# Attention probabilities turned by VectorE and SBUF-to-SBUF DMAs instead of TensorE, one pair later

## The chip, the core and the metric

The kernel runs on one core of one Trainium2 chip. The metric is the device time of one execution in microseconds (us), median of several runs. TensorE (PE) does the matrix products, VectorE (DVE) and ScalarE (ACT) the elementwise work, GpSimd (POOL) and SyncE (SP) issue DMAs; SP's queue carries all weights.

## What is computed

One layer over 384 nodes with 1024 features, all in float32: graph attention with 16 heads and an edge mask, a linear-attention mixer, and a mixture of 8 experts. The change touches the graph attention and the start of what follows it:

```python
q = x @ wq.T + bq                      # k, v alike; x is 384 x 1024, H = 16, D = 64
q2 = (q @ wiq.T + biq).reshape(N, H, D).transpose(1, 0, 2)      # k2, v2 alike
scores = jnp.einsum('hnd,hmd->hnm', q2, k2) * scale + mask[None]
attn = jax.nn.softmax(scores, axis=-1)
out = jnp.einsum('hnm,hmd->hnd', attn, v2)
out = out.transpose(1, 0, 2).reshape(N, OUT_F)
return out @ wo.T + bo
...
x = x + _L0_gnn_ref(xn, ...) + _L0_mix_ref(xn[None], ...)[0]
```

After this come a layer norm, the routing of each node to one of 8 experts, and the experts' two products.

## The kernel before

Each engine has a program of its own, written out by hand; semaphores order them, and nothing is scheduled by a planner. Weights come as quarters of 128 x 1024 on SP's queue into a ring of four slots (`raw`). A quarter is split by ScalarE (hi part) and VectorE (lo part) into `wsp` (`prep`), and a product then runs in three passes over the hi and lo parts (`PASSES`), 24 TensorE products of 384 columns for a feature quarter (`feature_major`). Results lie in the banks of `ps` and are taken out by ScalarE and VectorE (`acc_part`: hi part, then lo part); `acc_free` says that a bank is free.

The attention runs over eight pairs of heads. A round `pair(p)` on TensorE projects q and then k of pair p, and between the k products transposes the probabilities of pair p-1 (nine blocks of 128 x 128 for each head, `transpose_probs`), then multiplies them with v (`attend(p - 1)`) and makes the scores of pair p (`score`, 18 products in three passes). VectorE adds the mask and takes the maxima (`maxima`), ScalarE takes exponentials and sums (`exps`), VectorE divides (`normalise`), ScalarE copies the transposed probabilities out of `ps` (`pt_part`). In the same rounds both split the next two quarters, and VectorE does the statistics and the scaling of the mixer's rows (`residual_statistics`, `scaled`) one row block at a time.

After the last scores TensorE multiplies the attention output with `wo` (`project(h, t, j)`: half h of the columns, row block t, quarter j; `project_all(j)` is h = 0 for all t, 18 products of 512 columns). Its first products write banks that held the last scores, so they wait for `maxima` (`scores_read`). VectorE adds each finished row block to the residual (`projected`), and `transpose_x2(t)` turns the centred rows for the routing. SP then loads the expert blocks (`load_block`) into 30 places, each as soon as it is free.

Line 1633 of the profile is `feature_major`, 1812 `transpose_probs`, 1822 `attend`, 1831 `score`, 1862 `project`, 1885 `transpose_x2`, 1785 the mixer's last product ahead of the loop; on VectorE 1273 is `maxima`, 1285 `normalise`, 1010 the lo split, 1022 `acc_part`, 1028 and 1030 statistics, 1303 `scaled`, 1340 and 1367 the row work after `project`.

Of the kernel before, what the change touches and what calls it, by code (L numbers as in the profile page):

```python
# [25 lines left out]
P = 128  # L26
# [47 lines left out]
QE = 8  # L74
ACCS = 2 * KT + NT + 3 * KT + 2 + 2 * FHT + 3 * (PAIRS - 1) + 1
# [7 lines left out]
U_X, U_H, U_V, UNITS = 30, 19, 18, 36  # L83
# [77 lines left out]
def graph_layer(nc, x, rowb, cols, consts, later, src_rows, dst_rows, src_cols, dst_cols, type_cols,  # L161
                type_weights, w_stream, w_experts, switch_w, b12, out):
    with ExitStack() as ctx:
# [24 lines left out]
        with nc.sbuf_tensor("probs_t", [P, 2, NT, N], F32) as probs_t:  # L188
            pass
# [10 lines left out]
        with nc.sbuf_tensor("edges_a", [P, 2, N], I32) as edges_a:  # L200
            pass
        qp = sb("qp", [P, 2, N], F32R)
        with nc.sbuf_tensor("edges_b", [P, 2, N], I32) as edges_b:
            pass
# [54 lines left out]
        probs = work[:].rearrange("p (s t n) -> p s t n", s=2, t=NT)  # L259
# [53 lines left out]
        s_ready, s_max, s_exp, s_norm = sem("s_ready"), sem("s_max"), sem("s_exp"), sem("s_norm")  # L313
        pt_ready, pt_out = sem("pt_ready"), sem("pt_out")
# [30 lines left out]
        block = ctx.enter_context(nc.Block(no_gpsimd_drain=True))  # L345

# [77 lines left out]
        def _(sp):  # L424
# [49 lines left out]

            for b in range(3):
                load_block(b)
            for j in range(RING):
                sp.wait_ge(w_lo, Q_WO + j + 1)
                load_block(3 + j)
# [197 lines left out]
        def _(act):  # L677
# [110 lines left out]
            acc_part(qp[:, 0, :], everyone, bias[:, B_IQ:B_IQ + 1])  # L788
            acc_part(kp[:, 0, :], everyone, bias[:, B_IK:B_IK + 1])
# [68 lines left out]
            def pair(p):  # L858

                exps(0)  # L860
# [11 lines left out]
            for p in range(1, PAIRS):  # L872
                pair(p)
# [1374 lines left out]
```

## Time and profile before

| what | us |
|---|---|
| median of 3 runs | 572.39 (571.92 to 573.86) |
| span of the profiled execution | 571.5 |
| TensorE busy in it | 547.2 (96%) |
| VectorE busy | 342.9 (60%) |
| ScalarE busy | 232.5 (41%) |
| GpSimd busy | 147.4 (26%) |
| attention loop, first scores to start of the output projection | about 335 to 436.6 |
| expert products | about 495 to 560 |

The profile is of one execution; its own time is the span, from the first to the last instruction. A busy TensorE is not TensorE at its peak, and its matrix products are pipelined, so that the chain of waits (where each piece ends when the next begins) gives the better duration of a group.

### The profile page before, as it was taken

The page shows a single profiled execution, that of the slowest core. Times are in us where ns is not written, and L with a number is a line of the kernel's source. Part 1 is how long each engine was busy: PE and PEld are TensorE (multiplying, and loading weights), DVE is VectorE, ACT ScalarE, POOL GpSimd, SP SyncE. Part 2 cuts the span into 40 slices and gives each one's busy share as a digit, 9 for nine tenths or more (in the row PEclk, how much of TensorE's full clock was granted, in tenths as well). Part 3 has the DMA queues.
Part 4 walks back from the last instruction along what each step waited for, and adds up shares of the span by engine and source line. Part 5 has one row for each costly group of instructions (what it writes and reads, how often), then busy time and mean ns, then how long its engine had stood idle before and what let it go on. Part 6 is the DMA issues. An engine that isn't in the chain of part 4 may idle for free.

```text
span 571.5 us, 8211 instructions
## 1 busy us (share of the span) xinstructions
PE 547.2 (96%) x3015; PEld 456.8 (80%) x3015; DVE 342.9 (60%) x703; ACT 232.5 (41%) x378; POOL 147.4 (26%) x161
## 2 busy tenths in 40 slices
PE   3989999999999999999999999999999998999995
PEld 3989998898999999998889888888887786633342
DVE  6679888961866545784315387777776777300124
ACT  3645564410133334373235256676767614320000
POOL 5625666770346430000440000010100211000020
PEclk9989999998999999999999999999999999999999
DMA  8656657640064364363299412243449889199963
GB/s 305 225 138 170 164 153 217 201 150 1 0 190 132 130 231 142 115 217 110 76 269 261 149 38 75 75 116 106 116 140 333 263 333 360 52 396 404 413 216 113
DMA packets 33782, 104.26 MB, mean 182 GB/s; under 512 B 5424, under 2 KB 9712, under 8 KB 33744
## 3 DMA queue, kind: packets, MB, share of 16 engines
q1 hardware_dynamic: 28224, 89.95, 45.7%
q0 software_dynamic: 5376, 13.29, 9.0%
q10 hardware_dynamic: 144, 0.52, 0.3%
q8 instruction: 22, 0.36, 0.2%
q14 instruction: 16, 0.13, 0.1%
HBM read 96.58 MB, written 5.60 MB: 179 GB/s over the span
## 4 chain that ended last, share of the span: by engine, by line
PE 83%; DVE 8%; ACT 2%; issue 2%; DMA 2%; POOL 1%; DVEq 0%; ACTq 0%
PE ps L1633 37%; PE ps L2027 9%; PE ps L1862 6%; PE ps L1647 6%; PE ps L1747 6%; PE ps L1822 3%; PE ps L1812 3%; PE ps L1717 2%; PE ps L1698 2%; PE ps L1785 2%; PE ps L1831 2%; PE ps L1973 2%; DVE wsp L1010 1%; DMA tw<-in_type_weights 1%; PE ps L2075 1%
## 5 line engine op out<-in xcount | busy, mean ns | idle before, releaser
L1633 PE MATMUL ps<-big,wsp 128*128 128x384 f32 x1392 | 250.7, 338 | 3.9 <-DVE wsp L1010 3.4
L1633 PEld LDWEIGHTS ps<-big,wsp 128*128 128x128 f32 x1392 | 241.7, 189 | 7.9 <-issue 5.5
L1010 DVE TENSOR_TENSOR wsp<-raw,wsp 128x1024 fp32r<-128x1024 f32 (+1 forms) x86 | 105.4, 1235 | 43.6 <-ACT wsp L689 31.8
L689 ACT ACTIVATE wsp<-raw 128x1024 fp32r<-128x1024 f32 x76 | 79.0, 1053 | 33.1 <-PE ps L1785 10.1
L598 POOL DMA_INDIRECT edge_table<-ef,eidx x48 | 57.1, 1189 | 32.8 <-DMA edge_table<-ef,eidx 21.3
L697 ACT ACTIVATE big<-ps,bias 128x384 f32 (+1 forms) x32 | 18.6, 582 | 94.8 <-PE ps L1633 80.1
L1022 DVE SCALAR_TENSOR_TENSOR big<-ps,bias,big 128x384 f32 (+1 forms) x32 | 19.8, 617 | 42.8 <-ACT big L697 42.1
L837 ACT ACTIVATE work<-work,snm 128x384 f32<-128x384 f32 x48 | 28.9, 605 | 19.9 <-DVE snm L1279 19.9
L2027 PE MATMUL ps<-blocks 128*64 128x512 f32 x160 | 36.5, 598 | 0.1
L1647 PE MATMUL ps<-wsp,big 128*128 128x512 f32 x144 | 33.0, 390 | 0.0
L1747 PE MATMUL ps<-wsp,big 128*128 128x512 f32 x144 | 32.8, 389 | 0.0
L1647 PEld LDWEIGHTS ps<-wsp,big 128*128 128x128 f32 x144 | 26.9, 188 | 5.8 <-DVE wsp L1010 0.3
L1747 PEld LDWEIGHTS ps<-wsp,big 128*128 128x128 f32 x144 | 27.0, 188 | 5.6
L1273 DVE CUSTOM_DVE_ANT_0 work<-ps,maskb 128x384 f32<-128x384 f32 x48 | 24.1, 553 | 3.9 <-issue 3.9
L2027 PEld LDWEIGHTS ps<-blocks 128*64 128x64 f32 x160 | 10.6, 136 | 19.6 <-issue 19.0
L1087 DVE SCALAR_TENSOR_TENSOR work<-codes,ef,maskb 128x384 f32<-128x384 int32 (+2 forms) x48 | 25.4, 578 | 0.0
L554 POOL TENSOR_SCALAR rs<-mv 128x1 f32<-128x1 f32 x12 | 6.2, 516 | 70.3 <-DVE mv L1030 43.0
L1540 DVE COPY maskb<-ps 128x512 f32<-128x512 f32 x4 | 2.8, 691 | 33.2 <-PE ps L2027 33.2
L635 POOL DMA_DIRECT2D tok<-rowbuf x3 | 2.8, 935 | 76.7 <-ACT tok L855 76.7
L845 ACT ACTIVATE probs_t<-ps 128x1152 f32<-128x1152 f32 x16 | 18.0, 1124 | 3.8 <-PE ps L1812 3.8
L1812 PE MATMUL ps<-cst,work 128*128 128x128 f32 x144 | 18.4, 273 | 0.1
L1862 PE MATMUL ps<-wsp,big 128*128 128x512 f32 x72 | 17.3, 394 | 0.8 <-DVE smx L1273 0.8
(265 smaller groups left out, 706.2 us busy)
## 6 DMA issues: line engine op xcount, KB each, us to landing
raw<-in_w_stream SPq DMA_DIRECT2D x85, 512.0 KB, 3.6
blocks<-in_w_experts SPq DMA_DIRECT2D x64, 512.0 KB, 8.7
rowbuf<-in_rowb POOLq DMA_DIRECT2D x6, 512.0 KB, 6.7
raw_x<-in_w_stream SPq DMA_DIRECT2D x4, 512.0 KB, 5.9
slot_y<-rowbuf POOLq DMA_DIRECT2D x7, 256.0 KB, 6.0
tok<-in_x SPq DMA_DIRECT2D x3, 512.0 KB, 4.2
edges_a<-in_src_rows SPq DMA_DIRECT2D x8, 192.0 KB, 4.1
edges_a<-in_dst_rows SPq DMA_DIRECT2D x8, 192.0 KB, 5.3
```

Source lines behind the costliest of these rows:

```text
L598: pool.indirect_dma_start(out=table, out_offset=bass.IndirectOffsetOnAxis(ap=eidx[:, c:c + 1], axis=0), in_=ef[:, 3, c:c + 1], in_offset=N ...
L689: nc.scalar.activation(w_split(slot if into is None else into, 0), raw[:, slot, :], ACT.Copy)\
L837: nc.scalar.activation(probs[:, s, t, :], probs[:, s, t, :], ACT.Exp, bias=snm[:, s, t:t + 1], scale=DH ** -0.5, accum_out=ssum[:, s, t:t ...
L1010: return nc.vector.tensor_tensor(dst, value, hi.bitcast(F32), ALU.subtract)
L1087: ins = nc.vector.scalar_tensor_tensor(out=into[k], in0=codes[buf][:, k * P:N], scalar=ef[:, 0, bass.ds(c + k, 1)], in1=maskb[:, k, k * P: ...
L1273: ins = nc.vector.tensor_tensor_reduce(out=probs[:, s, t, :], in0=ps[:, 2 + 3 * s + t, 0:N], in1=maskb[:, t, :], scale=1.0, scalar=3.0 * N ...
L1633: ins = nc.tensor.matmul(ps[:, bank, 0:N], w_split(slot, a)[:, k * P:(k + 1) * P], moving[:, b, k, :], start=(k == 0 and n == 0), stop=(k ...
L1647: ins = nc.tensor.matmul(ps[:, banks + t, :], stationary[:, b, k, t * P:(t + 1) * P], wsp[:, a, slot, kk * HALF:(kk + 1) * HALF], start=(k ...
L1747: ins = nc.tensor.matmul(ps[:, v_bank(group) + t, :].rearrange("p (c n) -> p c n", n=P), feat[3][:, b, k, t * P:(t + 1) * P], v_chunk_of(a ...
L1812: ins = nc.tensor.transpose(ps[:, b + mt, t * P:(t + 1) * P], probs[:, s, t, mt * P:(mt + 1) * P], ident)
L1862: ins = nc.tensor.matmul(ps[:, 2 + 3 * h + t, :], feat[0][:, b, k, t * P:(t + 1) * P], split_of(slot_of(Q_WO + h * RING + j), a)[:, kk * H ...
L2027: ins = nc.tensor.matmul(ps[s * SLOT:(s + 1) * SLOT, bank, :], stationary(k, s), rows[s][:, kk * HALF:(kk + 1) * HALF], start=False, stop= ...
```

## The change

The 16 sets of nine transposes leave TensorE. The probabilities of a pair are kept in one of three buffers (`turns`), laid out in four chunks of the key axis. VectorE transposes them in blocks of 32 x 32 in place (`turn_blocks`, one instruction for each head over 128 x 1152 values), and SP then exchanges the blocks between groups of 32 partitions with 16 DMAs a pair (`move`, 32 x 576 values each) into another of the buffers; these stand on SP's queue between the weight loads. The v projection reads its moving operand in a matching order (`by_quads`), and `attend` reads the exchanged buffer in runs of 32.

`attend(p)` stands two rounds after the scores of p rather than one, and q of pair p+1 is projected a round earlier, the first q ahead of the first scores. q and k are kept as plain float32 rows, taken out by ScalarE alone (`row_part`), and a score is one product in plain float32 (6 for a pair) instead of three passes. The second head's probabilities are divided by ScalarE. In the tail attend(6) and attend(7) stand among the products of `project`, and `project(1, 1, 0..2)` stands earlier. Expert blocks 0 to 2 are loaded after attend(6), as one buffer lies in their places.

```diff
+QUADS = 4
+CHUNK = 2 * NT * NT * 32
...
-        probs = work[:].rearrange("p (s t n) -> p s t n", s=2, t=NT)
+        turns = [turn_a[:], work[:],
+                 blocks[:, U_T:U_T + NT, :].rearrange("p u d -> p (u d)")[:, 0:QUADS * CHUNK]]
...
+        def probs_of(p, s, t):
+            return turns[p % 3].rearrange("p (j s t x) -> p s t j x", j=QUADS, s=2, t=NT)[:, s, t]
+        def blocks_of(p, s):
+            return turns[p % 3].rearrange("p (j s x) -> p s j x", j=QUADS, s=2)[:, s]
+        def quad(p, rows, chunk):
+            return turns[p % 3][32 * rows:32 * (rows + 1), chunk * CHUNK:(chunk + 1) * CHUNK]
+        def probs_t(p, s, mt):
+            return turns[(p + 2) % 3].rearrange("p (i s t m a) -> p s m t i a", i=QUADS, s=2, t=NT, m=NT)[:, s, mt]
+        def landed(p):
+            return 16 * QUADS * QUADS * (p // 2 + 1)
+        def attended(p):
+            return ACCS - 3 * (PAIRS - 4 - p) - 4 if p < PAIRS - 3 else ACCS - (PAIRS - 1 - p)
+        def k_made(p):
+            return ACCS - 3 * PAIRS + (4 if p == 1 else 3 * p)
...
+            def load_next(q):
+                load((ROW_OF[q - Q_PAIR0] if q < Q_WO else q) * P, slot_of(q), q - RING + 1)
+            def move(p):
+                sp.wait_ge(turned, 2 * (p + 1))
+                if p:
+                    sp.wait_ge(moved[(p - 1) % 2], landed(p - 1))
+                for i in range(QUADS):
+                    for j in range(QUADS):
+                        sp.dma_start(quad(p + 2, j, i), quad(p, i, j)).then_inc(moved[p % 2], 16)
+            for q in range(Q_PAIR0, Q_PAIR + 7):
+                load_next(q)
+            for p in range(PAIRS - 2):
+                move(p)
+                for q in range(Q_PAIR + 7 + 2 * p, min(Q_PAIR + 9 + 2 * p, Q_WO + RING)):
+                    load_next(q)
...
+            move(PAIRS - 2)
+            for j in range(RING):
+                if j == RING - 1:
+                    move(PAIRS - 1)
+                sp.wait_ge(w_lo, Q_WO + j + 1)
+                load_block(3 + j)
+            sp.wait_ge(acc_ready, attended(PAIRS - 2))
             for b in range(3):
                 load_block(b)
...
+            def row_part(dst, b):
+                bank = acc.n % 2
+                act.wait_ge(acc_free, acc.value)
+                act.wait_ge(acc_ready, acc.add())
+                nc.scalar.activation(dst, ps[:, bank, 0:N], ACT.Identity, bias=b).then_inc(acc_free, 1)
...
+            def normalise(p):
+                act.wait_ge(s_inv, p + 1)
+                for t in range(NT):
+                    ins = nc.scalar.activation(probs_of(p, 1, t), probs_of(p, 1, t), ACT.Copy,
+                                               scale=sinv[:, 1, t:t + 1])
+                ins.then_inc(s_norm, 1)
...
+            for p in range(PAIRS - 1):
+                prep(slot_of(q_no.n))
+                exps(p, 0)
+                exps(p, 1)
+                row_part(k_rows[:, (p + 1) % 2, :], bias[:, B_IK + p + 1:B_IK + p + 2])
+                normalise(p)
+                prep(slot_of(q_no.n))
+                if p + 2 < PAIRS:
+                    row_part(q_rows[:, p % 2, :], bias[:, B_IQ + p + 2:B_IQ + p + 3])
+                if p:
+                    out_part(p - 1)
+                if p in (2, 4, 6):
...
+            def turn_blocks(p, s):
+                nc.vector.transpose(blocks_of(p, s), blocks_of(p, s)).then_inc(turned, 1)
...
+            def softmax(p, between, read=None):
+                maxima(p, 0, read)
+                maxima(p, 1)
+                then(inverse(0))
+                for t in range(NT):
+                    ins = nc.vector.tensor_scalar(probs_of(p, 0, t), probs_of(p, 0, t), sinv[:, 0, t:t + 1],
+                                                  None, ALU.mult)
+                then(ins)
+                turn_blocks(p, 0)
+                inverse(1).then_inc(s_inv, 1)
+                between()
+                dve.wait_ge(s_norm, p + 1)
+                turn_blocks(p, 1)
+            dve.wait_ge(mask_in, 16)
+            for p in range(PAIRS - 1):
+                softmax(p, lambda: prep(slot_of(q_no.n)))
+                prep(slot_of(q_no.n))
+                if p < 2 * NT:
+                    if p % 2:
+                        scaled(p // 2)
+                    else:
+                        residual_statistics(p // 2)
+                acc.add(2 if p + 2 < PAIRS else 1)
+                if p:
+                    out_part(p - 1)
+            softmax(PAIRS - 1, prep_x, s_read)
+            for _ in range(3):
+                prep_x()
+            then(nc.vector.memset(kp_row.bitcast(F32), 0.0))
+            out_part(PAIRS - 2)
+            prep_x()
+            out_part(PAIRS - 1)
...
+            def by_quads(a):
+                return a.rearrange("p (j c n) -> p c j n", j=QUADS, c=NT)
...
-                pe.wait_ge(pt_out, pt_no.add(2))
+                pe.wait_ge(moved[p % 2], landed(p))
                 bank = open_acc()
                 for mt in range(NT):
                     for s in range(2):
-                        ins = nc.tensor.matmul(ps[s * DH:(s + 1) * DH, bank, 0:N], v_rows[mt][:, v_cols(p, s)],
-                                               probs_t[:, s, mt, :], start=(mt == 0), stop=(mt == NT - 1))
+                        ins = nc.tensor.matmul(
+                            ps[s * DH:(s + 1) * DH, bank, 0:N].rearrange("p (t i a) -> p t i a", t=NT, i=QUADS),
+                            v_rows[mt][:, v_cols(p, s)], probs_t(p, s, mt), start=(mt == 0), stop=(mt == NT - 1))
                 ins.then_inc(acc_ready, 1)
-
-            def score(t):
-
-                for n, (a, b) in enumerate(PASSES):
-                    for s in range(2):
-                        rows = slice(s * DH, (s + 1) * DH)
-                        ins = nc.tensor.matmul(ps[:, 2 + 3 * s + t, 0:N], qp[rows, a, t * P:(t + 1) * P],
-                                               kp[rows, b, :], start=(n == 0), stop=(n == 2))
+                assert acc.value == attended(p)
+            def score(p, t):
+                for s in range(2):
+                    rows = slice(s * DH, (s + 1) * DH)
+                    ins = nc.tensor.matmul(ps[:, 2 + 3 * s + t, 0:N], q_rows[rows, p % 2, t * P:(t + 1) * P],
+                                           k_rows[rows, p % 2, :], start=True, stop=True)
                 return ins
 
-            def pair(p):
-
-                first = Q_PAIR + 2 * (p - 1)
-                feature_major(slot_of(first), feat[1])
-                feature_major(slot_of(first + 1), feat[2], {2: lambda: transpose_probs(0), 4: lambda: transpose_probs(1)})
-                attend(p - 1)
...
             for p in range(1, PAIRS):
-                pair(p)
+                project_k(p)
+                if p + 1 < PAIRS:
+                    project_q(p + 1)
+                if p >= 2:
+                    attend(p - 2)
+                pe.wait_ge(acc_free, k_made(p))
+                pe.wait_ge(s_max, 2 * p)
+                for t in range(NT):
+                    ins = score(p, t)
...
             project_all(0, scores_read)
+            project_all(1)
+            project_all(2)
+            attend(PAIRS - 2)
             pe.wait_ge(s_max, HEADS)
-            transpose_probs(0, 5)
-            project_all(1)
-            pe.wait_ge(pt_out, HEADS - 1)
-            transpose_probs(1, 5)
-            project_all(2)
-            attend(PAIRS - 1)
-            assert acc.value == ACCS
-
             for j in range(3):
                 pe.wait_ge(w_lo, Q_WO + RING + j + 1)
                 project(1, 0, j)
+            project(1, 1, 0)
+            attend(PAIRS - 1)
+            assert acc.value == ACCS
+            project(1, 1, 1)
+            project(1, 1, 2)
             pe.wait_ge(acc_free, acc.value)
             project_all(3)
             pe.wait_ge(w_lo, Q_MOE)
             project(1, 0, 3).then_inc(w_started, 1)
-            for j in range(RING):
-                project(1, 1, j)
+            project(1, 1, 3)
             pe.wait_ge(wo_sum, 1)
             transpose_x2(0)
             project(1, 2, 0)
```

On TensorE, in the attention loop (`ps<-big,wsp` are projections, 64x384 attend, the others with 128x384 scores, 128x128 transposes), a round before and two rounds now:

```order
L1633 MATMUL ps<-big,wsp 128x384 x30
L1812 MATMUL ps<-cst,work 128x128 x9
L1633 MATMUL ps<-big,wsp 128x384 x6
L1812 MATMUL ps<-cst,work 128x128 x9
L1633 MATMUL ps<-big,wsp 128x384 x12
L1822 MATMUL ps<-probs_t,blocks 64x384 x6
L1831 MATMUL ps<-kp,qp 128x384 x18
```

```order
L1706 MATMUL ps<-big,wsp 128x384 x48
L1883 MATMUL ps<-turn_a,blocks 64x384 x6
L1893 MATMUL ps<-k_rows,q_rows 128x384 x6
L1706 MATMUL ps<-big,wsp 128x384 x48
L1883 MATMUL ps<-work,blocks 64x384 x6
L1893 MATMUL ps<-k_rows,q_rows 128x384 x6
```

The projections are now in one piece, and a round has three kinds of products instead of four.

On VectorE, in the same loop, from the end of the maxima of one pair to the next maxima, before and now (`wsp<-raw,wsp` are splits, `tok` the mixer's rows, `big<-ps` the output part of attend):

```order
L1279 TENSOR_SCALAR snm<-smx 128x3
L1283 RECIPROCAL sinv<-ssum 128x3
L1285 TENSOR_SCALAR work<-work,sinv 128x384 x3
L1283 RECIPROCAL sinv<-ssum 128x3
L1285 TENSOR_SCALAR work<-work,sinv 128x384 x3
L1022 SCALAR_TENSOR_TENSOR qp<-ps,bias,qp 128x384
L1010 TENSOR_TENSOR wsp<-raw,wsp 128x1024
L1303 SCALAR_TENSOR_TENSOR tok<-tok,mv,rowbuf 128x1024
L1010 TENSOR_TENSOR wsp<-raw,wsp 128x1024
L1022 SCALAR_TENSOR_TENSOR kp<-ps,bias,kp 128x384
L1022 SCALAR_TENSOR_TENSOR big<-ps,bias,big 128x384
```

```order
L1345 TENSOR_SCALAR snm<-smx 128x3
L1350 RECIPROCAL sinv<-ssum 128x3
L1384 TENSOR_SCALAR work<-work,sinv 128x4x96 x3
L1354 STREAM_TRANSPOSE work<-work 128x4x288
L1350 RECIPROCAL sinv<-ssum 128x3
L1072 TENSOR_TENSOR wsp<-raw,wsp 128x1024
L1354 STREAM_TRANSPOSE work<-work 128x4x288
L1072 TENSOR_TENSOR wsp<-raw,wsp 128x1024
L1370 SCALAR_TENSOR_TENSOR tok<-tok,mv,rowbuf 128x1024
L1084 SCALAR_TENSOR_TENSOR big<-ps,bias,big 128x384
```

Two block transposes have come in; three multiplications and the lo parts of q and k have gone.

On TensorE in the tail, from the last scores to the first transposes of x2 (`128x512` are products of the output projection), before and now:

```order
L1831 MATMUL ps<-kp,qp 128x384 x18
L1862 MATMUL ps<-wsp,big 128x512 x18
L1812 MATMUL ps<-cst,work 128x128 x9
...
L1862 MATMUL ps<-wsp,big 128x512 x18
L1822 MATMUL ps<-probs_t,blocks 64x384 x6
L1862 MATMUL ps<-big 128x512 x18
L1862 MATMUL ps<-wsp,big 128x512 x18
L1862 MATMUL ps<-xsp,big 128x512 x6
L1862 MATMUL ps<-big 128x512 x18
L1862 MATMUL ps<-xsp,big 128x512 x6
L1885 MATMUL ps<-cst,rowbuf 128x128 x8
```

```order
L1893 MATMUL ps<-k_rows,q_rows 128x384 x6
L1931 MATMUL ps<-wsp,big 128x512 x54
L1883 MATMUL ps<-blocks 64x384 x6
L1931 MATMUL ps<-big 128x512 x24
L1883 MATMUL ps<-turn_a,blocks 64x384 x6
L1931 MATMUL ps<-big 128x512 x12
L1931 MATMUL ps<-wsp,big 128x512 x18
L1931 MATMUL ps<-xsp,big 128x512 x12
L1954 MATMUL ps<-cst,rowbuf 128x128 x8
```

attend stands twice; 24 products lie between the two, and 42 instead of 66 between the last attend and the transposes of x2.

## Rows read from the trace of the kernel before

**Rows 1.** The page: the span, and busy time by engine (us, share, instructions).

```profile
span 571.5 us, 8211 instructions
...
PE 547.2 (96%) x3015; PEld 456.8 (80%) x3015; DVE 342.9 (60%) x703; ACT 232.5 (41%) x378; POOL 147.4 (26%) x161
```

**Rows 2.** The chain of waits, 325 to 480 us: start, duration, what (x instructions).

```profile
324.93 7.27 PE ps L1785 x32
...
349.36 5.41 PE ps L1633 x30
354.76 0.98 PE ps L1812 x9
355.75 1.05 PE ps L1633 x6
...
357.78 2.11 PE ps L1633 x12
359.89 2.09 PE ps L1822 x12
361.98 1.79 PE ps L1831 x16
...
436.59 4.36 PE ps L1862 x18
...
441.02 1.18 PE ps L1812 x9
442.20 4.12 PE ps L1862 x18
...
451.41 2.09 PE ps L1822 x12
...
468.70 0.87 PE ps L1885 x8
```

**Rows 3.** Timeline, DVE and ACT: start, duration, engine, line, operation, out<-in [idle before].

```profile
343.45 1.28 DVE L1028 BATCH_NORM_STATS2 stats<-tok 128x6 f32<-128x512 f32 x2
...
352.60 0.17 DVE L1279 TENSOR_SCALAR snm<-smx 128x3 f32<-128x3 f32 x1
...
353.31 1.08 DVE L1285 TENSOR_SCALAR work<-work,sinv 128x384 f32<-128x384 f32 x3
...
354.78 0.56 ACT L697 ACTIVATE qp<-ps,bias 128x384 fp32r<-128x384 f32 x1
...
356.63 1.22 DVE L1010 TENSOR_TENSOR wsp<-raw,wsp 128x1024 fp32r<-128x1024 f32 x1
...
357.77 1.28 DVE L1303 SCALAR_TENSOR_TENSOR tok<-tok,mv,rowbuf 128x1024 f32<-128x1024 f32 x1
...
362.64 0.62 DVE L1022 SCALAR_TENSOR_TENSOR big<-ps,bias,big 128x384 fp32r<-128x384 f32 x1 [0.96 <-ACT big L697]
```

**Rows 4.** Weight loads on SP: time of one issue (min/median/max ns), and to landing.

```profile
L432 SPq DMA_DIRECT2D raw<-in_w_stream x85: 327/328/697, 2.2 to 418.8; - x85
...
DMA to landing us min/median/max: 3.0/3.6/8.8
```

**Rows 5.** Timeline of PE, then windows of 2 us (us, busy by engine, PEclk, DMA).

```profile
34.64 9.62 PE L1633 MATMUL ps<-big,wsp 128*128 128x384 f32 x46 [2.34 <-DVE wsp L1010]
...
34.00:36.00 2.00, 1.36 (x4) 1.37 (x5) 1.86 (x7) 1.80 (x3) 0.00 (x0) 0.56 0.26 57
36.00:38.00 2.00, 2.00 (x8) 2.00 (x8) 2.00 (x3) 0.52 (x1) 0.00 (x0) 0.58 0.52 205
```

**Rows 6.** Timeline of DVE after the attention, columns as in rows 3.

```profile
459.32 0.69 DVE L1340 TENSOR_TENSOR tok<-tok,ps 128x512 f32<-128x512 f32 x1 [1.49 <-PE ps L1862]
...
463.38 1.75 DVE L1010 TENSOR_TENSOR big<-rowbuf,big 8x1536 fp32r<-8x1536 f32 x1
...
466.86 0.75 DVE L1367 TENSOR_SCALAR rowbuf<-tok,mv 128x1024 f32<-128x1024 f32 x1
```

**Rows 7.** A window of 2 us after the last prefetched expert block, columns as in rows 5.

```profile
486.00:488.00 2.00, 2.00 (x11) 1.65 (x10) 1.93 (x6) 0.00 (x0) 0.00 (x0) 1.00 0.11 43
```

More of the change, by code:

```diff
@@ L187, in graph_layer @@
         tok = sb("tok", [P, NT, D])
-        with nc.sbuf_tensor("probs_t", [P, 2, NT, N], F32) as probs_t:
+        with nc.sbuf_tensor("turn_a", [P, QUADS * CHUNK], F32) as turn_a:
             pass
@@ L201, in graph_layer @@
             pass
+        with nc.sbuf_tensor("q_rows", [P, 2, N], F32) as q_rows:
+            pass
         qp = sb("qp", [P, 2, N], F32R)
         with nc.sbuf_tensor("edges_b", [P, 2, N], I32) as edges_b:
+            pass
+        with nc.sbuf_tensor("k_rows", [P, 2, N], F32) as k_rows:
             pass
@@ L1367, in centred @@
                 nc.vector.tensor_scalar(x2[t], tok[:, t, :], mv[:, t, 0:1], None, ALU.subtract).then_inc(x2_done, 1)
-            normalise(0)
-            normalise(1)
-            for _ in range(5):
-                prep_x()
-            then(nc.vector.memset(kp_row.bitcast(F32), 0.0))
-            prep_x()
-            out_part(PAIRS - 1)
             eid = cst[:, C_EID:C_EID + EXPERTS]
@@ L1623, in open_acc, with feature_major @@
                 return bank
-            def feature_major(slot, moving, between={}):
+            def by_quads(a):
+                return a.rearrange("p (j c n) -> p c j n", j=QUADS, c=NT)
+            def feature_major(slot, moving, order=None):
                 open_quarter()
@@ L1629, in feature_major @@
                 for k in range(KT):
[L1630 to L1631 removed]
                     for n, (a, b) in enumerate(PASSES):
[L1633 to L1635 removed]
+                        rows, to = moving[:, b, k, :], ps[:, bank, 0:N]
+                        if order:
+                            rows, to = order(rows), to.rearrange("p (c j n) -> p c j n", j=QUADS, c=NT)
+                        ins = nc.tensor.matmul(to, w_split(slot, a)[:, k * P:(k + 1) * P], rows,
+                                               start=(k == 0 and n == 0), stop=(k == KT - 1 and n == 2))
                         if k == 0 and n == 0:
@@ L1720, in _ @@
                 ins.then_inc(num_ready, 1)
-            for _ in range(3):
+            for order in (None, None, by_quads):
                 with repeat(pe, 2, turn):
                     for j in range(RING):
-                        feature_major(j, feat[0])
+                        feature_major(j, feat[0], order)
             pe.wait_ge(num_free, NT)
```

128 lines of the change are left out of this document (36 added, 92 removed).

## The prediction

> **What bounds the kernel now.** The page first: TensorE is busy 96% of a 571.5 us span [rows 1], so it is the bound almost everywhere and only what shortens TensorE's own queue, or makes it wait, moves the end. The profiled span is 0.9 us under the 572.39 us median, and I carry this 0.9 through. The second view is the chain of work that ended last, between 325 and 470 us [rows 2]. There a round of the attention loop (one pair of heads) is read piece by piece, and the pieces touch: 48 projection matmuls in three pieces (5.41 + 1.05 + 2.11 = 8.57 us, so 4.29 for 24), two sets of nine transposes (0.98 each), the attend products (2.09) and the scores (1.79), 14.4 us in all. Nothing else is on it. The third view is VectorE and ScalarE in the same rounds [rows 3], which are now under TensorE; the question of this change is whether they stay there.
>
> **TensorE, part by part.** (a) *Transposes*: 16 sets of nine go. In the seven rounds that is 7 x 1.96 = 13.7 us; in the tail 1.18 for the first set [rows 2] and 0.98 for the second, 2.16 us. (b) *Scores*: 18 single-pass products become 6 plain fp32 ones. The nearest row is attend, also 6 plain fp32 products of 384 columns, with its two heads side by side on the array: 2.09 us. Scores put their two heads side by side too, in rows instead of columns of the array, and the 18 of before do overlap (1.79 us). I take 2.1 us; the low end is today's 1.79, the high end is no overlap, two times 1.9 = 3.8 us. (c) *Order*: attend(p) stands two rounds later, the q projection one round earlier. The first q projection now fills the gap before the first scores. A full round becomes 8.57 + 2.09 + 2.1 = 12.76 us; round 1 has no attend (10.7), round 7 has no q projection (4.29 + 2.09 + 2.1 = 8.5). (d) The v projection and attend read their moving operand in runs of 32 columns. No row has such runs; I take nothing, as the reads are one column after another either way.
>
> With down products ending at 332.2 [rows 2], the first scores end at 332.2 + 4.3 + 2.1 = 338.6 (call it S0). TensorE alone would end the last scores at 338.6 + 10.7 + 5 x 12.76 + 8.5 = 421.6.
>
> **VectorE, the new bound.** Per round, counted from the end of the scores, which is 349.36 here [rows 2, 3]: maxima done at +3.4; the first multiplication starts at +3.95 (353.31) and takes 1.08, so +5.05. Then the first block transpose. Its price is not in the trace: 1152 elements a partition. The nearest rows are one-output fp32 passes: 1024 elements in 1.22 and 1.28, 1.2 ns an element, so 1.3 us. The low end is the rate of the multiplication (1.08 for 1152: 1.1); the high end, twice the time of those passes, 2.5 us. Taken: 1.3, to +6.35. Reciprocal, +6.5. A weight split (about 1.15 until the next one starts) and, beside it, ScalarE's three normalisations (0.5 each, by the 0.56 of the 384-column activation, so +8.1); second transpose to +9.4; second split to +10.55. Then statistics (1.28 and about 0.2 to close them, rounds 0, 2, 4) or scaling (1.2 to the next start, rounds 1, 3, 5), and the output part of attend (0.6, from round 1). The lo parts of q and k, 2 x 0.6, are gone. Sum over softmax 0 to 6: 12.1 + 3 x 12.35 + 2 x 12.65 + 11.15 = 85.6 us. So VectorE is free for the last scores at 338.6 + 85.6 = 424.2, while TensorE gave them at 421.6. The projection of the attention output writes the banks that the maxima read, so TensorE waits for the first of them: 424.9 (+0.55 and a hop). Before, this start was at 436.59 [rows 2]. **Gain so far 11.7 us**, with a wait of 3.3 us in it. Behind that wait on TensorE the whole tail is queued.
>
> ScalarE does exps, k rows, normalise, two splits, q rows and the output part, under 10 us a round: covered. k rows are written 6.1 us after the scores, needed after 8.57; that holds while VectorE's backlog is under 2.5 us.
>
> **The moves.** 16 DMAs of 72 KB a pair, on SP's queue, each issue 0.33 us [rows 4] (I allow 0.43, as 16 come in one burst): 5.3 to 6.9 us. They wait for both transposes (+9.4), so the last is issued at +16, and lands 3.0 to 3.6 us later by the loads' rows [rows 4], 8.8 as the high end: +19.6, at most +25. attend needs them at 12.76 + 8.57 = +21.3. Covered by 1.7 us; at the high end attend waits 3.5 us. Queued behind them on SP are the weight loads two quarters further, which have a whole round in hand. In the tail, counted from the end of the scores of pair 6: VectorE turns to the last pair at +11.3 and is through at +20.7, issue 6.1, landing 3.3: +30; attend(7) is reached at +31.8. Expert blocks 0 to 2 are loaded later, but the DMA queues stand almost empty (43 GB/s) from 486 us [rows 7], a cover of 10 us for 4 us.
>
> **The tail.** From the start of the output projection to the first transpose of x2 it took 468.70 - 436.59 = 32.1 us [rows 2]. Now: 3 x 4.12, attend 2.09, 24 products (5.5), attend(7) 2.09: 22.05 us to the end of attend(7). Then VectorE is free 4.3 us later (457.8, the idle start ahead of 459.32, against attend's end at 453.5) [rows 2, 6], adds three row blocks (459.32 to 463.38, 4.05), splits the biases (1.75), and needs 2.45 for row block 0 of the second half (465.15 to 467.6) [rows 6]: 12.55 us after attend(7). TensorE has only 12 + 18 + 12 products for that time, 9.6 us, since of the 24 products that stood between that row block and the transposes 18 have gone ahead: a **new wait of 2.9 us** where before 15.2 us of work (453.5 to 468.7) hid it. 22.05 + 12.6 = 34.65, a loss of 2.55 us against 32.1 (the 2.16 us of transposes are already counted in it).
>
> **The clock.** After an idle time of 2.34 us on TensorE the profile shows a granted clock of 0.56 and 0.58 in the next two slices of 2 us, before it is back at 1.0 [rows 5]: 1.2 GHz for most of 4 us instead of 2.4, 1.8 us lost. Both new waits (3.3 and 2.9) are longer. I charge 1.8 us for each, 3.6 together; nothing is the low end.
>
> **Sum.** 571.5 - 11.7 + 2.55 + 3.6 = 566.0 us of span, 566.9 us as a median.
>
> **Rivals.**
> 1. *The clock stays up* at both waits: 563.3 us. For it: rows 5 are one case only. Against it: both waits are longer than that one. Chance 0.12.
> 2. *VectorE bounds the loop* (ends slower). There are 14 transposes between S0 and the tail, so each 0.1 us on their price is 1.4 us; from 1.7 us each on, the gain is gone. At 2.5 us: 566.9 + 14 x 1.2 = 583.7. For it: VectorE is within 0.2 us of TensorE's round already, and no row has this operation. Against it: all fp32 passes run near one element a cycle. Chance 0.17.
>    The Trainium skill (VectorE: DVE Perf Modes, "The three transpose paths") gives 311 ns for a 128x128 transpose on VectorE and 390 ns on TensorE; nine of the former would be 2.8 us, an estimate, and the sum 588. Its price for TensorE is far above this trace's, nine in 0.98 us, 109 ns each, so a good part of 311 ns may be a fixed cost that one large instruction pays once.
> 3. *Scores don't overlap* (3.8 us): here a full round is 14.5 us, S0 and each round 1.7 later; TensorE is then the bound and the wait at the output projection is short: it starts at about 434.4. 571.5 - 2.2 + 2.55 + 1.8 = 573.7, median 574.6. Against it: the overlap of before. Chance 0.12.
> 4. *The moves land late* (8 us instead of 3.3): from scores to the scores two rounds on is then 16 + 8 + 2.09 + 2.1 = 28.2 us, 14.1 a round instead of 12.76, over five rounds 6.7 us: 573.6, with a late attend(7) up to 576. For it: 16 transfers at once from 32 partitions each. Chance 0.13.
> The transposes are gone from TensorE in any case (the order shows none), so "it doesn't do what it says" has no weight. The forecast has 0.42; 0.04 is left for slow reads of 32-column runs, above 590.
>
> **How the numbers follow.** 0.3% is 1.7 us, about what a measurement of this kernel can tell from no change. Faster (under 570.7): forecast, rival 1 and the mild ends of 2 and 4, 0.58. Within: 0.13. Slower: 0.29. The range goes from rival 1 with cheap scores, 562, to a transpose of 2.2 us, 579; outside lie the slow half of rival 2 and the rest.
>
> **What would show it.** Right: no fp32 identity products in the loop; rounds of 12.7 to 12.9 us in the chain; VectorE without idle time in the loop; TensorE waiting 2 to 5 us for the last maxima and about 3 us for x2, each followed by a low clock. Wrong: a block transpose much over 1.3 us, a score group at 3.8 us, attend waiting for a DMA, or 32-column reads above 180 ns a product.

## The result and the profile after

The changed kernel takes **591.29 us** (median of 4 runs, 588.33 to 593.4) beside 572.46 us for the kernel before on the same chip: a ratio of 1.031, 95% interval 1.028 to 1.034. The forecast was 566.9 us in a range of 562 to 579. The kernel became 3% slower where 1% faster was forecast.

The page of the changed kernel, span and busy time by engine, then shares of the chain that ended last, by engine and by line (1706 is `feature_major`, 508 the moves, 1883 `attend`, 1893 `score`, 1931 `project`, 1954 `transpose_x2`, 1354 the block transpose, 1338 the maxima):

```profile
span 589.4 us, 7980 instructions
...
PE 544.1 (92%) x2823; PEld 441.1 (75%) x2823; DVE 347.0 (59%) x679; ACT 227.4 (39%) x386; POOL 147.0 (25%) x161
...
PE 63%; DVE 14%; SPq 9%; ACT 5%; issue 4%; DMA 3%; DVEq 0%; POOL 0%; ACTq 0%
PE ps L1706 27%; SPq L508 9%; PE ps L2095 9%; PE ps L1719 6%; PE ps L1819 6%; PE ps L1883 3%; DVE wsp L1072 2%; PE ps L1789 2%; PE ps L1770 2%; PE ps L1857 2%; PE ps L1931 2%; PE ps L2041 2%; PE ps L2143 1%; DVE big L1072 1%; DMA blocks<-turn_a 1%
```

TensorE does less (192 instructions fewer than in [rows 1]) but is busy 92% of a longer span, and for 9% of it the end hangs on SP *issuing* moves. The waits of TensorE in the same kernel (who, released by what: us in total, times, longest) say where the time goes:

```profile
PE ps L1883 <- DMA turn_a<-work: 8.2, 2, 4.5
...
PE ps L1883 <- DMA work<-blocks: 4.1, 1, 4.1
...
PE ps L1883 <- DMA blocks<-turn_a: 3.3, 2, 2.9
PE ps L1954 <- DVE rowbuf L1444: 3.1, 1, 3.1
PE ps L1931 <- DVE smx L1338: 3.1, 1, 3.1
```

The last two are the forecast's two new waits (2.9 and 3.3 us). The first three, 15.6 us, are `attend` waiting for the exchange, which the forecast had as covered. TensorE's timeline (start, duration, operation, [idle before it]) puts them in place:

```profile
335.29 2.21 PE L1893 MATMUL ps<-k_rows,q_rows 64*128 64x384 f32 x12
...
348.11 8.62 PE L1706 MATMUL ps<-big,wsp 128*128 128x384 f32 x48
359.66 3.69 PE L1883 MATMUL ps<-blocks 128*64 128x384 f32 x12 [2.93 <-DMA blocks<-turn_a]
...
374.05 2.16 PE L1883 MATMUL ps<-turn_a,blocks 128*64 128x384 f32 x12
...
390.93 3.79 PE L1883 MATMUL ps<-work,blocks 128*64 128x384 f32 x12 [4.06 <-DMA work<-blocks]
...
422.62 4.11 PE L1883 MATMUL ps<-turn_a,blocks 128*64 128x384 f32 x12 [4.50 <-DMA turn_a<-work]
426.66 3.05 PE L1893 MATMUL ps<-k_rows,q_rows 64*128 64x384 f32 x12
...
441.57 14.12 PE L1931 MATMUL ps<-wsp,big 128*128 128x512 f32 x54 [3.13 <-DVE smx L1338]
...
467.61 4.11 PE L1883 MATMUL ps<-turn_a,blocks 128*64 128x384 f32 x12 [3.68 <-DMA turn_a<-work]
...
485.13 1.06 PE L1954 MATMUL ps<-cst,rowbuf 128*128 128x128 f32 x8 [3.13 <-DVE rowbuf L1444]
```

In the loop every second attend waits (a wait holds back TensorE's next round but not the softmax of the scores already made, so the next exchange has that much more time), and an attend behind a wait of 2.9 us or more takes 3.7 to 4.1 us instead of 2.16. The windows of 2 us around the first one (columns as in [rows 5]) show why:

```profile
358.00:360.00 2.00, 0.34 (x2) 0.20 (x4) 2.00 (x2) 1.25 (x2) 0.00 (x0) 1.00 0.60 143
360.00:362.00 2.00, 2.00 (x10) 0.78 (x8) 1.55 (x2) 0.00 (x0) 0.00 (x0) 0.53 0.89 313
362.00:364.00 2.00, 2.00 (x10) 0.69 (x8) 0.00 (x0) 0.61 (x2) 0.00 (x0) 0.61 0.88 292
```

The granted clock is near 1.2 GHz for 4 us behind the wait. The exchange itself, first SP's timeline, then the issues of one destination (min/median/max ns) and all their landings:

```profile
347.26 10.89 SPq L508 DMA_DIRECT2D blocks<-turn_a  x16
...
359.69 10.02 SPq L508 DMA_DIRECT2D turn_a<-work  x16
...
375.22 12.92 SPq L508 DMA_DIRECT2D work<-blocks  x16
...
406.47 14.28 SPq L508 DMA_DIRECT2D turn_a<-work  x16
```

```profile
L508 SPq DMA_DIRECT2D blocks<-turn_a x48: 512/591/2370, 347.3 to 451.6; - x48
...
DMA to landing us min/median/max: 1.9/2.4/5.6
```

Against [rows 4]: a move is issued in 0.59 us (0.63 from one to the next) where a weight load took 0.33, and lands in 2.4 us where a load took 3.6. Sixteen take 10 to 14.3 us of SP, where 5.3 to 6.9 was forecast. The bursts of pairs 1, 3 and 5 take 10.0 us each, those of pairs 0, 2 and 4, the ones that attend waits for, 10.9, 12.9 and 14.3: single issues in them take 1.1 to 1.9 us. Most of those of pairs 2 and 4 stand beside the two DMAs with which GpSimd adds to a row block of the mixer (`tok`), as here in pair 2:

```profile
378.31 1.69 SPq L508 DMA_DIRECT2D work<-blocks  x1
```

```profile
378.45 0.94 POOL L690 DMA_DIRECT2D tok<-rowbuf  x1 [27.70 <-ACT tok L922]
383.62 0.87 POOL L692 DMA_DIRECT2D tok<-in_x  x1 [4.23 <-DMA tok<-rowbuf]
```

**The bill.** The output projection starts at 441.57, forecast 424.9: 16.7 us late. Counted from the end of the first scores (337.4 here, 338.6 in the forecast) it is 17.8 us, of which the three waits are 11.5 us (2.93 + 4.06 + 4.50) and the half clock behind them 6.1 (attend 3.69 + 3.79 + 4.11 for 3 x 2.16, scores 0.11 + 0.84). From there to the x2 transposes it is 43.56 us, forecast 36.45 with the first clock charge: 7.1 late, of which 6.6 are waits of 0.40 and 3.68 at the last attends and their slow products (1.95 + 0.53).

### The profile page after: what moved, and what is told of

Same layout as the page of the kernel before. It is cut to its first block, busy times and chain, and to the rows that moved or that the text cites. A ratio compares the mean times of both kernels' runs of the same rounds, so it can differ in the third digit from the quotient of the medians.

```text
span 589.4 us, 7980 instructions
## 1 busy us (share of the span) xinstructions
PE 544.1 (92%) x2823; PEld 441.1 (75%) x2823; DVE 347.0 (59%) x679; ACT 227.4 (39%) x386; POOL 147.0 (25%) x161
## 4 chain that ended last, share of the span: by engine, by line
PE 63%; DVE 14%; SPq 9%; ACT 5%; issue 4%; DMA 3%; DVEq 0%; POOL 0%; ACTq 0%
PE ps L1706 27%; SPq L508 9%; PE ps L2095 9%; PE ps L1719 6%; PE ps L1819 6%; PE ps L1883 3%; DVE wsp L1072 2%; PE ps L1789 2%; PE ps L1770 2%; PE ps L1857 2%; PE ps L1931 2%; PE ps L2041 2%; PE ps L2143 1%; DVE big L1072 1%; DMA blocks<-turn_a 1%
## 5 line engine op out<-in xcount | busy, mean ns | idle before, releaser
L1706 PE MATMUL ps<-big,wsp 128*128 128x384 f32 x1392 | 247.8, 337 | 4.4 <-DVE wsp L1072 3.5
L1084 DVE SCALAR_TENSOR_TENSOR big<-ps,bias,big 128x384 f32 (+1 forms) x32 | 19.6, 613 | 60.3 <-ACT big L752 59.6
L1719 PEld LDWEIGHTS ps<-wsp,big 128*128 128x128 f32 x144 | 26.9, 188 | 5.8 <-DVE wsp L1072 0.3
L1819 PEld LDWEIGHTS ps<-wsp,big 128*128 128x128 f32 x144 | 27.0, 188 | 5.6
L2095 PEld LDWEIGHTS ps<-blocks 128*64 128x64 f32 x160 | 10.6, 136 | 19.6 <-issue 19.0
L1931 PEld LDWEIGHTS ps<-wsp,big 128*128 128x128 f32 x72 | 14.6, 204 | 6.9 <-issue 3.7
L1893 PE MATMUL ps<-k_rows,q_rows 64*128 64x384 f32 x96 | 18.6, 522 | 0.0
L1883 PE MATMUL ps<-turn_a,blocks 128*64 128x384 f32 x36 | 10.4, 734 | 8.2 <-DMA turn_a<-work 8.2
L776 ACT ACTIVATE work<-ps,bias 128x384 f32<-128x384 f32 x16 | 9.3, 579 | 20.7 <-PE ps L1706 20.7
```

The source lines that it names most:

```text
L1084: nc.vector.scalar_tensor_tensor(out=dst, in0=ps[rows, bank, 0:N], scalar=b, in1=hi.bitcast(F32), op0=ALU.add, op1=ALU.subtract).then_inc( ...
L1706: ins = nc.tensor.matmul(to, w_split(slot, a)[:, k * P:(k + 1) * P], rows, start=(k == 0 and n == 0), stop=(k == KT - 1 and n == 2))
L1719: ins = nc.tensor.matmul(ps[:, banks + t, :], stationary[:, b, k, t * P:(t + 1) * P], wsp[:, a, slot, kk * HALF:(kk + 1) * HALF], start=(k ...
L1819: ins = nc.tensor.matmul(ps[:, v_bank(group) + t, :].rearrange("p (c n) -> p c n", n=P), feat[3][:, b, k, t * P:(t + 1) * P], v_chunk_of(a ...
L1883: ins = nc.tensor.matmul(ps[s * DH:(s + 1) * DH, bank, 0:N].rearrange("p (t i a) -> p t i a", t=NT, i=QUADS), v_rows[mt][:, v_cols(p, s)], ...
L1931: ins = nc.tensor.matmul(ps[:, 2 + 3 * h + t, :], feat[0][:, b, k, t * P:(t + 1) * P], split_of(slot_of(Q_WO + h * RING + j), a)[:, kk * H ...
```

## Experiments

The theory after the result (A): what attend waits for is the time of SP's issues, through the price of one. Rivals: the landing or the engines' bandwidth is the limit (B); VectorE or the new order is too slow in any case (C). Each edit is against the changed kernel (that of moves_first against two_queues), and only its main lines are shown.

**wide4: four issues a pair, the same bytes**

```diff
                 for i in range(QUADS):
-                    for j in range(QUADS):
-                        sp.dma_start(quad(p + 2, j, i), quad(p, i, j)).then_inc(moved[p % 2], 16)
+                    part = slice(i * CHUNK, (i + 1) * CHUNK)
+                    sp.dma_start(turns[(p + 2) % 3][:, part], turns[p % 3][:, part]).then_inc(moved[p % 2], 16)
```

> The blocks are not exchanged between partitions: a pair's 1.18 MB go in 4 DMAs of 128 x 576 that stay in their partitions, so the output is not the reference's; everything else is the changed kernel's. Theory A (the time of SP's issues, 16 x 0.63 us a pair, is what attend waits for): 4 issues take 2 us at most, attend never waits for a DMA, the output projection starts near 425 to 427 us of the span and the time is 566 to 569 us. Theory B (the bytes, or the DMA engines, are what takes the time): the waits stay and the time is over 585 us.

566.79 us, ratio 0.988 (0.984 to 0.992). Its SP timeline and TensorE's:

```profile
347.38 2.48 SPq L508 DMA_DIRECT2D blocks<-turn_a  x4
```

```profile
423.90 14.10 PE L1931 MATMUL ps<-wsp,big 128*128 128x512 f32 x54 [3.27 <-DVE smx L1338]
...
460.76 1.06 PE L1954 MATMUL ps<-cst,rowbuf 128*128 128x128 f32 x8 [3.14 <-DVE rowbuf L1444]
461.58 3.02 PE L1931 MATMUL ps<-big 128*128 128x512 f32 x12
```

The blocks stay in their partitions here, so that the result is not the reference's. With 2.4 to 3.7 us of issuing a pair in place of 10 to 14 no attend waits, and the rest of the forecast stands near its numbers (566.9; start 424.9, waits 3.3 and 2.9). C falls. An issue of 288 KB costs 0.60 to 0.61 us (median): no more than one of 72 KB.

**tiny16: sixteen issues, a ninth of their bytes** (and a seventeenth for the other bytes)

```diff
-                        sp.dma_start(quad(p + 2, j, i), quad(p, i, j)).then_inc(moved[p % 2], 16)
+                        sp.dma_start(quad(p + 2, j, i)[:, 0:64], quad(p, i, j)[:, 0:64]).then_inc(moved[p % 2], 16)
+                wide = [turns[n % 3].rearrange("p (j x) -> p j x", j=QUADS)[:, :, 64:576] for n in (p + 2, p)]
+                sp.dma_start(wide[0], wide[1]).then_inc(moved[p % 2], 16)
```

> 16 DMAs a pair carry only 32 x 64 values each (a ninth of the bytes), and one more DMA of 128 x 4 x 512 carries the rest without exchange (output not the reference's). Theory A with a fixed price for each issue: 17 issues at 0.6 us, time 591 to 596 us. Theory A with a price that follows the size: issues of 0.1 to 0.3 us, time 566 to 575 us. Theory B (bytes): as many bytes as before, time near 591 us but with SP's issues short.

606.55 us, a single run, 10 us above the forecast for a fixed price. The issues of one destination, 8 KB each:

```profile
L508 SPq DMA_DIRECT2D blocks<-turn_a x48: 529/591/1506, 345.5 to 455.9; - x48
```

The same 591 ns as for 72 KB: the bytes don't set the price of an issue. That the attends wait even longer (33.5 us) comes from the seventeenth DMA, the last in the line, which lands in 5.5 us; how far bytes lengthen the landing is not shown by this run.

**split_act: twelve on SP, four on ScalarE**

```diff
-                for i in range(QUADS):
+                for i in range(QUADS - 1):
...
+            def move_last(p):
+                act.wait_ge(turned, 2 * (p + 1))
...
+                for j in range(QUADS):
+                    act.dma_start(quad(p + 2, j, QUADS - 1), quad(p, QUADS - 1, j)).then_inc(moved[p % 2], 16)
```

> The last 4 of the 16 DMAs of each pair are issued by ScalarE, 12 stay on SP; nothing else changes. Theory A: SP is through after 12 x 0.63 = 7.6 us, the last block lands at +9.4 + 7.6 + 2.4 = +19.4 us of a round, before attend at +21.3; ScalarE's round grows from about 9.5 to 12 us and stays under TensorE's 12.8. Time 567 to 571 us. Theory B (bytes): unchanged, 588 to 593 us.

577.87 us, ratio 1.010 (1.0065 to 1.0135): between the two forecasts, a miss for both. Attend waits 7.7 us in four places (15.6 before), the projection starts at 431.48. A quarter of the issues off SP is worth 13 us. Two things keep the rest. The four issues on ScalarE take 2.7 to 3.7 us in the loop, ahead of its output part, which VectorE then waits for, so that the second transpose of pairs 2 to 5 ends 11.2 to 13.1 us after the scores (9.7 to 10.7 in wide4). And SP's twelve take 9.8 and 9.4 us in pairs 2 and 4, where 7.6 was forecast.

**dram4: out to DRAM in one DMA, back in four**

```diff
+                sp.dma_start(turn_dram, turns[p % 3]).then_inc(sent, 16)
+                between()
+                sp.wait_ge(sent, 16 * (p + 1))
+                rows = turn_dram.rearrange("(i a) (j x) -> j a i x", i=QUADS, j=QUADS)
+                for j in range(QUADS):
+                    sp.dma_start(turns[(p + 2) % 3][32 * j:32 * (j + 1), :].rearrange("p (i x) -> p i x", i=QUADS),
+                                 rows[j]).then_inc(moved[p % 2], 16)
```

> The exchange goes through DRAM: one DMA of 128 x 2304 values out, and after it has landed 4 DMAs of 32 x 4 x 576 back, 5 issues a pair; the two weight loads stand between. Theory A: turned at +9.4, out landed by +13.4, back issued by +15.3 and landed by +19.3, before attend at +21.3: 566 to 570 us. Theory B (bytes; here twice as many): over 591 us.

598.95 us, ratio 1.045 (1.040 to 1.050), a miss. The issues are cheap (0.33 to 0.43 us), but two landings now stand in a row, 5.2 and 6.2 us in the median and up to 10, and attend waits 26.4 us:

```profile
PE ps L1888 <- DMA turn_a<-turn_dram: 14.4, 2, 8.7
...
PE ps L1888 <- DMA work<-turn_dram: 7.5, 2, 5.4
PE ps L1888 <- DMA blocks<-turn_dram: 4.5, 1, 4.5
```

**three_queues: eight on SP, four on ScalarE, four on GpSimd**, and **three_queues_tail**, with `project(1, 1, 0..3)` together behind `project(1, 0, 3)`

```diff
+            def move_pool(p):
...
+                for j in range(QUADS):
+                    pool.dma_start(quad(p + 2, j, 2), quad(p, 2, j)).then_inc(moved_pool[p % 2], 16)
...
+            for p in range(PAIRS):
+                if p % 2 == 0 and p < 2 * NT:
+                    rstd(p // 2, 2 * NT + p // 2)
+                move_pool(p)
+                if p in (2, 4, 6):
+                    chain((p - 2) // 2)
```

> The full exchange with its 16 DMAs a pair, 8 issued by SP, 4 by ScalarE, 4 by GpSimd (whose waits for the mixer's rows are put in order with them). Theory A (a fixed price of an issue on one queue): SP is through 5.1 us after the turn, ScalarE 3 us, GpSimd 4 to 5 us; the last block lands by +9.4 + 5.1 + 3 = +17.5 us of a round, attend at +21.3 never waits, and the time is that of the four wide DMAs, 566 to 569 us. If it is 572 or more, something other than the issues holds the exchange (landing, or a queue's order).

> As three_queues, and the four products project(1, 1, 0..3) stand together behind project(1, 0, 3) again, as in the kernel before. If my account of the tail holds, the wait of 3.1 us for x2 goes and attend(7) is reached 4.1 us earlier, at 30.5 us after the scores of pair 6 against a landing at 29: 563 to 566 us, 3 us under three_queues. If attend(7) waits instead, nothing is won.

578.45 us (ratio 1.011, 1.006 to 1.015) and 578.18 us, both misses by 9 us or more. SP's issues no longer bind; two other queues do, as the waits of three_queues show (1918 is `attend`):

```profile
PE ps L1918 <- DMA work<-blocks: 5.5, 1, 5.5
PE ps L1918 <- ACT k_rows L871: 4.3, 3, 1.4
```

ScalarE's issues delay its k rows, and GpSimd's moves of pair 5 stand behind a DMA of the mixer that it waits 7.9 us for.

**wide4_tail: wide4 with that order of the tail**

```diff
-            project(1, 1, 0)
             attend(PAIRS - 1)
             assert acc.value == ACCS
-            project(1, 1, 1)
-            project(1, 1, 2)
...
-            project(1, 1, 3)
+            for j in range(RING):
+                project(1, 1, j)
```

> As wide4 (no exchange, output not the reference's), with project(1, 1, 0..3) together behind project(1, 0, 3). With the blocks landed in time the wait of 3.1 us for x2 goes: 563 to 564.5 us, against 566.8 for wide4. If the time stays at 566 to 567 us, the wait was covered by something else, or a new wait took its place.

563.96 us, ratio 0.985 (0.980 to 0.989), 2.8 us under wide4. The wait of 3.1 us for x2 falls to 0.3, and 1.3 us come back in front of `project_all(3)`, for the output part of the last attend: the forecast's account of the tail (18 products moved ahead, then missing) is shown.

**two_queues: eight on SP, eight on GpSimd, none on ScalarE**, and **two_queues_tail**

```diff
+            for p in range(3):
+                move_pool(p)
             for t in range(NT):
-                rstd(t, 2 * NT + t)
...
+                if t < NT - 1:
+                    move_pool(2 * t + 3)
                 pool.wait_ge(mix_shifted, 16 * (t + 1))
                 pool.dma_start(tok[:, t, :], x[t * P:(t + 1) * P, :], accum_op=ALU.add).then_inc(mix_done, 16)
+                move_pool(2 * t + 4 if t < NT - 1 else PAIRS - 1)
```

> 8 moves of a pair on SP, 8 on GpSimd, none on ScalarE; GpSimd's moves of pairs 3 and 5 are issued while it would wait for the first addition of the mixer's row block. Theory A (issue price of the moves on SP is what was wrong, and the third queues added the new waits of three_queues): SP has 8 x 0.634 = 5.1 us, GpSimd 8 x 0.52 = 4.2 us, so both are issued about as early as the forecast said; ScalarE has its old round. No attend waits over 1 us, k rows no wait, output projection from 424 to 426, 566 to 569 us. Rival (the exchange itself, 16 DMAs from 32 partitions each, is the limit): landing over 4.5 us after the last issue and attend waiting 1 to 3 us in every second round, 573 to 578 us. Second rival (VectorE is slowed or delayed by GpSimd's issuing): VectorE's round over 13.5 us, over 575 us.

> two_queues with project(1, 1, 0..3) all behind project(1, 0, 3), as in wide4_tail. Theory A: the wait for x2 (3.1 us) is gone and the time is 2 to 3 us below two_queues, 564 to 566 us, a version that beats the kernel before by over 1%. Rival (attend(7) waits for its moves, as only 18 products are left between the two attends): the gain is eaten, 0 to 1 us below two_queues.

578.3 us (ratio 1.008, 1.006 to 1.010) and 576.37 us (1.006, 1.004 to 1.009): a miss by some 10 us each. Attend still waits in rounds 2, 4 and 6. GpSimd's timeline says why:

```profile
349.47 0.23 POOL L615 TENSOR_SCALAR rs<-mv 128x1 f32<-128x1 f32 x1 [43.79 <-DVE mv L1115]
...
350.31 4.24 POOL L702 DMA_DIRECT2D blocks<-turn_a  x8
```

SP began the same exchange at 346.86. In pairs 0, 2 and 4 GpSimd first worked on the mixer's statistics, which VectorE makes only after the second block transpose. That suggested one more edit.

**moves_first: the moves ahead of those statistics**, and **moves_first_tail**

```diff
             def move_pool(p):
-                if p % 2 == 0 and p < 2 * NT:
-                    rstd(p // 2, 2 * NT + p // 2)
                 pool.wait_ge(turned, 2 * (p + 1))
...
                         pool.dma_start(quad(p + 2, j, i), quad(p, i, j)).then_inc(moved_pool[p % 2], 16)
+                if p % 2 == 0 and p < 2 * NT:
+                    rstd(p // 2, 2 * NT + p // 2)
```

> two_queues with GpSimd's eight moves of pairs 0, 2 and 4 ahead of the mixer's inverse deviation, so that they do not wait for VectorE's statistics (GpSimd began them 3.5 us after SP in two_queues, and TensorE waited 3.9, 1.7 and 3.2 us for exactly these pairs). Theory A: the three waits shrink to under 1 us together, the output projection starts near 425.5, 567 to 570 us. Rival (what was late is the landing, not the issue on GpSimd): waits of 2 us or more stay at those attends, 573 to 578 us.

> moves_first with project(1, 1, 0..3) all behind project(1, 0, 3). Theory A: 564 to 567 us, below the kernel before by over 1%. Rival (attend(7) or x2 finds another wait of 1 to 3 us in place of the one taken away): within 1 us of moves_first.

**567.17 us**, ratio 0.990 (0.987 to 0.993), and **565.64 us**, ratio 0.989 (0.987 to 0.992). The second is the fastest kernel that does all of the computation, 1.1% under the kernel before. Timelines of moves_first, SP and GpSimd, then TensorE (1907 attend, 1955 project):

```profile
345.90 6.32 SPq L514 DMA_DIRECT2D blocks<-turn_a  x8
...
357.98 4.95 SPq L514 DMA_DIRECT2D turn_a<-work  x8
```

```profile
346.16 3.98 POOL L700 DMA_DIRECT2D blocks<-turn_a  x8 [41.03 <-DVE turn_a L1377]
```

```profile
355.30 2.16 PE L1907 MATMUL ps<-blocks 128*64 128x384 f32 x12
...
368.04 2.16 PE L1907 MATMUL ps<-turn_a,blocks 128*64 128x384 f32 x12
...
406.70 2.16 PE L1907 MATMUL ps<-turn_a,blocks 128*64 128x384 f32 x12 [0.35 <-DMA turn_a<-work]
...
422.86 14.09 PE L1955 MATMUL ps<-wsp,big 128*128 128x512 f32 x54 [3.27 <-DVE smx L1361]
```

The same sixteen DMAs with the same bytes, issued from two queues, end the waits (0.35 us is left in the loop) and bring the rounds to 12.75 us (355.30 to 368.04), forecast 12.76. That decides for A and against B: the sixteen transfers themselves are in time once the issuing is shared. Against the changed kernel the edit takes away two things at once, half of SP's issues and the neighbourhood of the mixer's DMAs, as GpSimd now issues its moves first; no run separates them.

## Why the prediction was wrong

**The step that failed** is "each issue 0.33 us (I allow 0.43, as 16 come in one burst): 5.3 to 6.9 us". It took the price from loads of DRAM into SBUF [rows 4]; a DMA from SBUF to SBUF costs SP 0.59 us, 0.63 from one to the next, with single ones up to 2.4, and sixteen took 10.0 to 14.3 us.

For pair 0, counted from the end of its scores at 337.4: transposed at +9.8 (forecast +9.4), last move issued at +20.1 (+16), landed at +22.2 (+19.6). attend was wanted at +19.3, since round 1 has no attend of its own, not at the +21.3 of a full round: the stated cover of 1.7 us was not there in this round even at the forecast's price.

The high end was missing too: "covered by 1.7 us; at the high end attend waits 3.5 us" varied the landing only. The row's own maximum of 697 ns gives 11.2 us of issuing, a last landing at +23.9 and, by rival 4's formula, (20.6 + 3.3 + 2.09 + 2.1) / 2 = 14.05 us a round; measured were 15.1 and 15.6 (scores 1, 3 and 5 end at 348.1, 378.3 and 409.5). What is above that is the half clock behind each wait, 1.6 to 2.8 us, which rival 4 did not charge, and the long single issues. Rival 4 had the right place (attend waits for a DMA) by a wrong mechanism: the landing was 2.4 us in the median, not 8.

**How much of it is the price.** Pair 2 is turned 9.7 us after its scores (365.52). attend(2) is reached at 386.87, +21.35, and starts only at 390.93, +25.4. With the burst of pair 1, whose last move is issued 9.4 us behind the first and lands in 2.0, the last block of pair 2 would be there at +21.2, an estimate: no wait of 4.06 us. The same sum for pair 4 takes away its 4.50. For pair 0 it leaves 2.2 of 2.93 us. So the median price by itself eats the cover and makes most of the first wait; the two longer ones need the long single issues as well, and the landings drawn out beside them.

**The cover was thinner than stated for one more reason.** The forecast lets the moves start at +9.4 in every round, though its own sum has VectorE 2.6 us behind TensorE at the end of the loop. In wide4, where no attend waits, pairs 0 to 5 are turned at +9.8, +11.1, +10.7, +10.4, +9.9 and +9.7. In pair 1 that alone uses up the 1.7 us.

**What held**, in wide4 (first number, or the only one) and moves_first, where the issues are out of the way:

| term | forecast | measured |
|---|---|---|
| block transpose | 1.3 (1.1 to 2.5) | 1.38 |
| scores in plain fp32 | 2.1 | 2.14 from start to next start |
| reads in runs of 32 | nothing | attend 2.09 from start to next start, as in [rows 2] |
| full round | 12.76 | 12.75 |
| output projection starts | 424.9 | 423.90, 422.86 |
| its wait for the maxima | 3.3 | 3.27 |
| wait for x2 | 2.9 | 3.14, 3.13 |
| time | 566.9 | 566.79, 567.17 |

A row of the block transpose in the changed kernel:

```profile
354.73 1.38 DVE L1354 STREAM_TRANSPOSE work<-work 128x1152 f32<-128x1152 f32 x1
```

Nine 128x128 blocks in 1.38 us are 0.15 us each. The 311 ns that the Trainium skill gives for one of bf16 (VectorE: DVE Perf Modes, "The three transpose paths") would make 2.8, an estimate; the trace of one large float32 instruction is at half of it. Rivals 2 and 3 fall with these rows.

**The clock charge** of 1.8 us each was right in kind and uneven in size. Behind the wait for the maxima wide4 takes 14.10 us for 54 products that take 12.4 at full clock (3 x 4.12, [rows 2]), 1.7 us. Behind its wait for x2 the clock stayed up: 12 products in 3.02 us, where moves_first took 4.40 and the changed kernel 4.58. But the second charge came later. From the x2 transposes to the end wide4 takes 565.3 - 460.76 = 104.5 us, where the kernel before took 571.5 - 468.7 = 102.8 [rows 1, 2], and the granted clock of wide4 falls some 12 us behind the wait (columns as in [rows 5]):

```profile
472.00:474.00 2.00, 1.52 (x19) 1.00 (x19) 1.65 (x11) 0.47 (x1) 0.00 (x0) 0.73 1.03 416
474.00:476.00 2.00, 1.54 (x9) 1.32 (x6) 2.00 (x4) 1.84 (x6) 0.00 (x0) 0.50 1.02 420
476.00:478.00 2.00, 2.00 (x8) 1.61 (x6) 1.04 (x8) 0.61 (x4) 0.00 (x0) 0.50 1.04 416
```

Six products of 512 columns take 2.90 us there, 1.63 in the kernel before. In the kernel before, and in wide4_tail without the wait, no slice between 456 and 490 us is under 1.00. In moves_first the clock falls twice, at 460 to 464 and at 474 to 481 us. So a low clock goes with this wait in both kernels; what decides when it comes is not shown.

## What to carry to other kernels

A DMA has three prices: the issue on its queue, the landing and the bytes. Where many small ones stand in front of one consumer, multiply the issue price by their number first, taken from rows of the same kind (SBUF to SBUF, not loads), and carry its maximum into the range. If that product exceeds the cover, share the issues with a queue that waits for nothing at that place, and check what each queue does just ahead of them. See also which other DMAs run beside the burst: here the longest waits went with single issues of two to three times the price, most of them beside GpSimd's DMAs.

## What the runs showed of the hardware

- Issue price on SP, SBUF to SBUF, in the median: 0.59 us for 8 KB and for 72 KB, 0.60 to 0.61 for 288 KB; with DRAM at one end 0.33 to 0.43, but 0.44 to 0.59 for the two loads right behind a burst of moves. On GpSimd the same moves took 0.50 to 0.52 us each (moves_first, eight in 3.98), on ScalarE 0.62 to 0.86 (split_act).
- Two queues issued side by side at nearly full rate: in the loop of moves_first SP's eight took 4.95 to 6.4 us while GpSimd's eight took 4. The Trainium skill (DMA: Bandwidth & Descriptors, "Issuing engines are not separate DMA queues") says that issuing on several engines saves only the time on the sequencer, usually small beside the DMA. The trace agrees with the first half; here that time was the larger part, 10 us for sixteen beside a landing of 2.4, and sharing it took out all but 0.35 us of the loop's waits.
- Some bursts hold single issues of up to 2.4 us (sixteen in 12.9 or 14.3 instead of 10.0 us), mostly in every second pair. In pairs 2 and 4 of the changed kernel eight took 1.1 to 1.9 us; seven of them overlap the time from issue to landing of one of GpSimd's 512 KB DMAs on `tok` (378.45 to 383.33, 383.62 to 389.50, 409.70 to 415.42 and 415.71 to 421.56). In three_queues one of these DMAs starts with the moves of pair 3 and one with those of pair 5 (387.76 and 417.00), and there SP's eight take 7.4 and 7.7 us, where those pairs take 4.96 in moves_first. The eighth, and the single ones of 1.6 to 2.0 us in pairs 0, 2 and 4 of moves_first, stand beside none of them, and what they wait for was not found.
- The clock behind a wait is not a fixed price. Attend behind 2.93 us of idle time took 3.69 us at a granted clock of 0.53 and 0.61; behind 2.97 us in two_queues_tail, and behind 2.86 in split_act, it took 2.16:

```profile
417.81 2.16 PE L1907 MATMUL ps<-turn_a,blocks 128*64 128x384 f32 x12 [2.97 <-issue]
```
